# Rotary embedding of a decoder kernel: the sine product moved from GpSimd to VectorE, behind the cosine product

### Which function is being tuned?

```python
def _apply_rotary(x, sin, cos):
    n = x.shape[-1] // 2
    x_flip = jnp.concatenate([-x[..., n:], x[..., :n]], axis=-1)
    return x * cos[None, :, None, :] + x_flip * sin[None, :, None, :]
...
q = jnp.einsum('bsd,hdk->bshk', x, W_Q) + b_Q
k = jnp.einsum('bsd,hdk->bshk', x, W_K) + b_K
...
q = _apply_rotary(q, sin, cos)
k = _apply_rotary(k, sin, cos)
scores = jnp.einsum('bqhd,bkhd->bhqk', q, k) / ATTN_SCALE
```

### What was edited?

The sine product of a block is issued on VectorE directly after its cosine product, with the same wait for the swap; GpSimd's part of the step is gone. The add still waits for both counters.

```diff
@@ vector engine, kind == "rotate"
                     r = (qraw, kraw)[w][G][:, 4 * h:4 * h + 4, :].rearrange("p i (b s) -> p i b s", b=QB)
                     dve.wait_ge(swapped[2 * w + h], 64 * (G + 1))
                     v.tensor_tensor(r, r, spread(Bc("cos"), [[0, 4], [0, QB], [1, S]]), ALU.mult).then_inc(rot_c, 1)
+                    r = swaps[G][:, w, 4 * h:4 * h + 4, :].rearrange("p i (b s) -> p i b s", b=QB)
+                    v.tensor_tensor(r, r, spread(Bc("sin"), [[0, 4], [0, QB], [1, S]]), ALU.mult).then_inc(rot_s, 1)
                 elif kind == "rope":
@@ gpsimd
-                elif kind == "rotate":
-                    G, w, h = args
-                    pool.wait_ge(swapped[2 * w + h], 64 * (G + 1))
-                    r = swaps[G][:, w, 4 * h:4 * h + 4, :].rearrange("p i (b s) -> p i b s", b=QB)
-                    p_.tensor_tensor(r, r, spread(Bc("sin"), [[0, 4], [0, QB], [1, S]]), ALU.mult).then_inc(rot_s, 1)
```

### What did one profiled run look like?

One profiled execution on the slowest core, in us unless ns is written; L12 is line 12 of the kernel. 1 busy time (PEld: TensorE's weight loads), 2 busy tenths in 40 slices (PEclk: granted clock), 3 DMA queues, 4 the chain that ended last, 5 costly groups with the idle time before them and its releaser, 6 DMA issues. The chain is left out here.

```text
span 741.7 us, 13986 instructions
## 1 busy us (share of the span) xinstructions
PE 580.1 (78%) x5667; PEld 441.4 (60%) x5668; DVE 497.1 (67%) x1108; ACT 305.5 (41%) x550; POOL 167.6 (23%) x106
## 2 busy tenths in 40 slices
PE   4887896238998968657899979897987788888744
PEld 2355464226787845536778868675865466765522
DVE  4488677676668577755684473949456687639875
ACT  3455443114344426424323344453234343336446
POOL 3001102201223210040222232535125253400000
PEclk9999999567999979968999999999988899999955
DMA  8011000000131130100122213443003320000000
GB/s 341 35 35 53 2 3 1 1 0 22 44 106 44 43 114 2 44 1 1 43 85 87 85 43 86 115 112 87 1 1 86 78 67 2 2 2 2 2 0 30
DMA packets 17302, 35.40 MB, mean 48 GB/s; under 512 B 1747, under 2 KB 12118, under 8 KB 16982
## 3 DMA queue, kind: packets, MB, share of 16 engines
q1 hardware_dynamic: 17238, 34.50, 15.6%
HBM read 25.58 MB, written 0.52 MB: 35 GB/s over the span
## 5 line engine op out<-in xcount | busy, mean ns | idle before, releaser
L595 PE MATMUL score<-parts 128*128 128x512 f32 x576 | 160.4, 416 | 10.6 <-DVE pw L1251 4.5
L1251 DVE TENSOR_TENSOR pw<-score,pT 128x512 f32<-128x512 f32 x96 | 65.9, 688 | 89.7 <-ACT pT L1481 89.5
L595 PEld LDWEIGHTS score<-parts 128*128 128x128 f32 x576 | 105.0, 195 | 30.8 <-DVE parts L1235 4.7
L1481 ACT ACTIVATE pT<-score 128x512 f32<-128x512 f32 x96 | 57.2, 597 | 158.8 <-PE score L595 158.7
L595 PEld LDWEIGHTS ptb<-moe,pw 128*128 128x128 f32 x768 | 100.4, 195 | 8.7 <-issue 2.4
L595 PE MATMUL ptb<-moe,pw 128*128 128x128 f32 x768 | 102.0, 278 | 0.0
L1578 POOL TENSOR_TENSOR parts<-moe,parts 128x512 fp32r<-128x512 f32 (+1 forms) x32 | 59.3, 1854 | 159.0 <-ACT parts L1469 159.0
L1543 POOL TENSOR_TENSOR rstd<-ve,mhalf 128x4 f32<-128x4 f32 x28 | 29.0, 1037 | 276.1 <-DVE ve L1048 276.1
L1415 ACT ACTIVATE pw<-pw 128x1024 f32<-128x1024 f32 x40 | 42.3, 1057 | 73.9 <-DVE pw L984 73.8
L1409 ACT ACTIVATE pT<-ptb 128x512 f32<-128x512 f32 x80 | 43.6, 594 | 46.1 <-PE ptb L753 45.9
L601 PE MATMUL unit<-sA,y 128*128 128x128 f32 x96 | 20.1, 349 | 49.4 <-DVE y L1054 34.2
(11 more groups left out here) (211 smaller groups left out, 895.5 us busy)
## 6 DMA issues: line engine op xcount, KB each, us to landing
moe<-in_w SPq DMA_DIRECT2D x16, 768.0 KB, 4.4
vb<-km SPq DMA_DIRECT2D x64, 128.0 KB, 2.4
moe<-in_w SPq DMA_DIRECT2D x16, 384.0 KB, 3.3
moe<-in_w3qkv SPq DMA_DIRECT2D x1, 1536.0 KB, 6.5
sB<-in_packB SPq DMA_DIRECT2D x1, 1024.5 KB, 9.1
sA<-in_packA SPq DMA_DIRECT2D x1, 899.5 KB, 4.8
km<-in_wf SPq DMA_DIRECT2D x1, 768.0 KB, 4.1
x<-in_x SPq DMA_DIRECT2D x2, 256.0 KB, 4.1
```

The lines of the kernel that those rows point to most:

```text
L595: return nc.tensor.matmul(o, l, r, start=first, stop=last, **kw)
L1251: v.tensor_tensor(pr[:, k % 4, :], score[k % 2][:, 512:1024], sg[:, k % 2, :], ALU.mult)\
L1481: a_.activation(sg[:, k % 2, :], score[k % 2][:, 0:512], ACT.Silu).then_inc(silued, 1)
```

### What were the times without the change?

| | |
|---|---|
| time, median of 3 runs | 745.52 us (744.28 to 749.46) |
| profiled execution | 743.53 us, span 741.7 us |
| granted TensorE clock, mean of the span | 0.903 |
| TensorE busy | 580.1 us (78%) |
| VectorE busy | 497.1 us (67%) |
| ScalarE busy | 305.5 us (41%) |
| GpSimd busy | 167.6 us (23%) |
| cosine products, VectorE, L1275 | 16, mean 1908 ns, 30.5 us |
| sine products, GpSimd, L1573 | 16, mean 2756 ns, 44.1 us |

### Did it help?

New time over old: 0.9952, so close to no change.

Over 21 runs of each kernel the median went from 746.58 to 742.73 us; the ratio is 0.9952, with a 95% interval of 0.9933 to 0.9970. The profiled execution of the changed kernel took 744.21 us (span 742.4), so the gain can't be seen in the two spans; it has to be looked for stretch by stretch.

The account below looks back on a forecast made before the run. The prediction took VectorE to set the pace where the change acts: 22 us of blocking, less 5 kept, less 19.5 added, called 2 us less or more, with the end moving about as much. It forecast 743.0 us, 737 to 748.

Parts of the forecast that it names:

- The step that an undisturbed product takes 1.22 us, so that 19.5 us are added: On VectorE, one more 128x1024 product for each of 16 blocks, 1.22 us each undisturbed, adds 19.5 us.
- The step that 22 us of VectorE's time are blocking, of which 5 stay: VectorE's cosine products (11.0 us) and adds (about 11) lose some 22 us to blocking; GpSimd's softmax products and splits keep 5.
- The step that VectorE's sum is 22 - 5 - 19.5, and that the end moves by about as much: VectorE's sum is about 22 - 5 - 19.5, 2 us less or more; stream order kept, the end moves about as much.
- the argument about crowded stretches: Through quarter 2 VectorE works almost without a gap and gains some 1.5 us; where it idled, nothing to win.
- The step that quarter 2 comes out 1.5 us shorter, the expert part a little less for each quarter: Quarter 2's crowded run comes out some 1.5 us shorter, the expert part a little less for each quarter.

Follow-up runs that it names:

- a second comparison: The changed kernel run again with no edit, measured against the kernel before: 743.18 us, ratio 0.9965 (0.9943 to 0.9988).

### Why was the prediction right in time, and wrong in its sum?

**The main cause of the outcome** (746.58 to 742.73 us): as long as GpSimd made the sine products, VectorE's cosine products and adds were held up behind them, 16.8 us in all, and this cost the program more than the sine products cost on VectorE. With the sine product left out on both engines the program took 735.99 us, 10.7 us less than with it on GpSimd (746.67 us beside it) and 6.7 us less than with it on VectorE. The hold-up itself: in these traces a product with two operands in SBUF on GpSimd and one on VectorE do not run together; whichever starts second is held up until the first has ended. With VectorE making the sine products and GpSimd multiplying a dead tile that nobody waits for, the adds took up to 3.35 us again and the program 765.05 us, 22.3 us more than the changed kernel. With GpSimd filling that tile with zeros instead, every sine product of VectorE stayed at 1.22 us and the program took 744.57 us. The Trainium skill, page "SBUF — State Buffer", section "SBUF: two separate sides", says it of the pair of ports that the two engines share: "The shared pair is an **exclusive lock**, not a bandwidth split", for a VectorE instruction with two SBUF inputs only against a GpSimd one that reads SBUF. This case agrees on both points: 3.0 us beside a product, nearly the 1.22 and 2.00 us one after the other, and 1.22 us beside a fill.

VectorE instructions with one operand in SBUF were not held up. In the trace before, an experts' product that reads its other operand from PSUM, and the softmax's sum, ran from start to end inside a sine product of GpSimd and took the 0.68 to 0.69 and 1.21 us that they take elsewhere:

```profile
468.83 2.79 POOL L1573 TENSOR_TENSOR vb<-vb,sB 128x1024 f32<-128x1024 f32 x1 [1.30 <-DMA vb<-km]
469.66 0.68 DVE L1251 TENSOR_TENSOR pw<-score,pT 128x512 f32<-128x512 f32 x1
...
592.04 3.07 POOL L1573 TENSOR_TENSOR vb<-vb,sB 128x1024 f32<-128x1024 f32 x1 [11.97 <-DMA vb<-km]
593.14 1.21 DVE L969 TENSOR_REDUCE sm<-pw 128x16 f32<-128x1024 f32 x1
```

**The step that an undisturbed product takes 1.22 us, so that 19.5 us are added.** Right: 16 sine products took 19.5 us.

**The step that 22 us of VectorE's time are blocking, of which 5 stay.** Right: cosine products and adds came to 61.2 us before, 22.2 above 32 times 1.22; after the change 4.8 us are left, on cosine products that meet GpSimd's softmax products and weight splits (subtractions ahead of the experts' matmuls).

**The step that VectorE's sum is 22 - 5 - 19.5, and that the end moves by about as much.** This step failed. 17 us freed and 19.5 us added leave VectorE with 2.5 us more work, so by the step's own rule the kernel would have gone from 745.5 to 748 us; the forecast of 743.0 us takes the 2.5 us as a gain. The trace has the sum's sign: VectorE's products rose from 61.2 to 63.3 us, and the end still came 3.9 us earlier (2.6 us in a second comparison). What the sum left out is that a microsecond of VectorE is not worth the same everywhere: on GpSimd the sine product cost the program 10.7 us for 16.8 us of hold-up, on VectorE 6.7 us for 18.9 us of work. A part of the reason is measured. VectorE's waits for the next swap (the DMA that brings a block's exchanged rows) ahead of its cosine products came to 16.0 us before, 13.6 us after and 17.5 us without any sine product, so 3.9 us of the new work fill time in which VectorE waited, but only 1.5 us of the hold-up did (in quarter 2, the third of the four groups of 256 tokens, the wait before the second cosine product shrank from 2.48 to 1.01 us). That the rest of the hold-up fell into crowded stretches, where VectorE goes from one instruction to the next, fits the rows but no run separates it. So the forecast's direction rests on the argument about crowded stretches, and its size, 2.5 us, on a sum that points the other way: that 743.0 us was met is in part luck.

**The step that quarter 2 comes out 1.5 us shorter, the expert part a little less for each quarter.** The first sizes were about right, but not what was left of them. In the expert part (quarters 0 and 1) the gain stays: 34.6 and 36.2 us became 33.9 to 34.0 in quarter 0, 49.0 and 49.2 became 47.9 to 48.1 in the rest, so 1.8 to 3.4 us over all pairs of traces. A part of it came by way of TensorE: with the sine products on GpSimd its matmuls in quarter 0 took 31.1 and 31.2 us at a granted clock of 0.95, with them on VectorE 29.64 to 29.65 us at 1.00 in all three traces. In the attention part (quarters 2 and 3) quarter 2's softmax came 1.7 us earlier and quarter 3's first cosine product 3.1 us, and by the end of the part nothing remained (96.5 to 96.8 us against 96.5 and 97.2). The sine product of 1.22 us ahead of quarter 3's softmax took back 1.1 us. After a wait of TensorE the next eight matmuls of the key projection took 3.4 to 3.6 us instead of 1.99, at a granted clock of 0.85 instead of 1.00 over that stretch. Some 20 us on, 64 matmuls took 3.73 us instead of 2.74. Moved in the expert part alone, the sine products gave a ratio to the kernel before of 0.9965 (0.9937 to 0.9993); in the attention part alone 0.9987 (0.9961 to 1.0014), no gain that can be measured.

**What stays open.** Whether a freer GpSimd queue has a share of its own: with the fills in its queue the program came out between the two kernels (0.9978, 0.9955 to 1.0001). There a weight split began 2.3 us later and held an add up for 2.2 us, and the expert part behind quarter 0 took 1.0 us more than in the changed kernel. That is the same hold-up, placed by the queue, and the times don't separate them. Why TensorE's clock fell in quarter 3 was not isolated either: with the sine products of that part on GpSimd the same matmuls took 1.99 us after waits of 2.3 and 3.0 us, in the changed kernel 3.55 us after a wait of 2.9, and without any sine product 3.07 us after a wait of 1.95. The later slow stretch does not go with the change alone: its 64 matmuls took 3.72 us also with the attention part's sine products on GpSimd and only those of the expert part moved.

### What carries over to other kernels?

Before giving GpSimd an elementwise product to relieve VectorE, look whether VectorE has two-operand products in SBUF at that time: here 16 products of 2.00 us on GpSimd held VectorE up for 16.8 us, nearly what they cost on VectorE itself (18.9 us). Look for one instruction with two lengths (1.22 and 3.03 us) and for what the other engine runs beside the long ones. Fills on GpSimd, and VectorE instructions that read one operand from PSUM, were harmless neighbours here (1.22 us beside a fill, 0.68 us inside a product). And value a freed microsecond by its stretch, not by the engine's sum: VectorE's products took 2.1 us more and the kernel was faster.

### What did the runs show of the hardware?

- The hold-up works both ways: VectorE's cosine product started first and took 1.22 us, and GpSimd's product beside it took 3.04 instead of 2.00 us.
- With both engines at work on the same blocks the loss was larger than expected: 27.2 us more on VectorE's products and 22.3 us more in the program, where about 8 had been expected.
- Two fills of 128x1024 for each block on GpSimd took 0.95 us each beside VectorE's products and changed none of them.
- In quarter 3 TensorE's clock fell with the change: eight matmuls took 1.99 us in both traces in which GpSimd made the attention part's sine products (granted clock 1.00 over the stretch in the kernel before), and 3.4 to 3.8 us in all five in which VectorE made them (0.85 in the changed kernel). What brought it about is not shown.
